# Weight products ahead of the roots of their norms, warm products in the gaps, and own tokens scaled later

## The diff under test

**First stage.** Fourteen warm products instead of eight ahead of the context's first product. Own tiles are scaled beside pairs 4 to 7 instead of 2 to 5 and added at pair 8; `turn` stands at pair 9 instead of 7, `gates` at 12 instead of 11, and four steps of the quantisation of weights one pair later.

**The norms of the last stage (and of batch 0 in the cross stage).** RIN, QNATC and FINAL multiply the centred, unscaled `y` and wait for `centred` alone. The root of the token is applied to their result: on VectorE with the factor 1 - lam for RIN (ScalarE has no part in it now), on ScalarE for QNATC (two half-width copies with a scale per partition), on VectorE for FINAL. For QNATC and FINAL the tokens are put in the partitions, so VARIANCE makes two columns of one number per token (four small products) and the root covers 128x2. VectorE makes the first bf16 part of the queries. The bias of the recurrence is brought in by a second output product with a scan that is computed once in the cross stage (`drift`). The bias of the last block is laid out as rows and loaded with `wp1`, which grows by a fifth.

**The end.** TOKENS transposes x as it is; VectorE copies it out and adds the tanh there, so no transposes come behind the tanh. A new item TANH for both batches stands last, and batch 0's FINAL and TOKENS stand inside the causal loop of batch 1.

**Order.** RIN stands directly behind VARIANCE, ROUT behind the first denominator; batch 0's last scores, value group and two denominators come behind the queries' product, partly behind the transposes of the queries.

**Warm products.** Three new groups of 3, groups of 14 for 8 and 8 for 3, 2 for 4, and the groups of RIN and QNATC go.

```diff
@@ -329,7 +329,7 @@
...
-                warm(8)
+                warm(14)
...
@@ -367,9 +367,9 @@
...
-                    if m == 7:
+                    if m == 9:
                         turn()
-                    if m == 11:
+                    if m == 12:
                         gates()
                     if m >= LAGV and m % 2 == 0:
...
@@ -487,16 +487,16 @@
...
-                    if 2 <= m < 2 + OT:
-                        o = m - 2
+                    if 4 <= m < 4 + OT:
+                        o = m - 4
...
-                    if m == 2 + OT:
+                    if m == 4 + OT:
...
-                    for step in {8: (0,), 9: (1, 2), 10: (3,), 12: (5,)}.get(m, ()):
+                    for step in {9: (0,), 10: (1, 2), 11: (3,), 13: (5,)}.get(m, ()):
                         weights.quantise_up(dve, quantizer, step)
...
@@ -1247,13 +1248,14 @@
...
-    out += down[0:3] + tops(3)[0:2] + down[3:] + [centre] + tops(3)[2:] + [variance, ("CVALUE", (0, 1)), ("CDEN", (0, 0))]
-    out += exps(3)[0] + [r_in] + exps(3)[1] + [r_out] + exps(3)[2]
+    out += down[0:3] + tops(3)[0:2] + down[3:] + [centre] + tops(3)[2:] + [variance, r_in, ("CVALUE", (0, 1)), ("CDEN", (0, 0)), r_out]
+    out += exps(3)[0]
     centre, variance, natural, *stacks = query_items(1)
-    out += [centre, ("CVALUE", (0, 2)), variance, ("CDEN", (0, 1)), natural, ("CVALUE", (0, 3)), ("CDEN", (0, 2))]
-    out += stacks + [("CDEN", (0, 3))]
-    out += causal[0:8] + [("COUT", 0)] + causal[8:17] + norm_items(0, FINISH)[0:1] + causal[17:24] + norm_items(0, FINISH)[1:] + causal[24:]
-    return out + norm_items(1, FINISH) + [(kind, n) for kind in ("FINAL", "TOKENS") for n in range(B)]
+    out += [centre, ("CVALUE", (0, 2)), variance, natural, ("CDEN", (0, 1))] + exps(3)[1] + exps(3)[2]
+    out += stacks + [("CVALUE", (0, 3)), ("CDEN", (0, 2)), ("CDEN", (0, 3))]
+    out += causal[0:8] + [("COUT", 0)] + causal[8:17] + norm_items(0, FINISH)[0:1] + causal[17:24] + norm_items(0, FINISH)[1:]
+    out += last_items(0) + causal[24:]
+    return out + norm_items(1, FINISH) + last_items(1) + [("TANH", n) for n in range(B)]
...
@@ -1362,6 +1366,10 @@
...
+        dve.wait_ge(self.lams, 7)
+        v.tensor_copy(self.hin[0][:, :], lam[:, 3:4].broadcast_to([P, L])).then_inc(self.lams, 1)
+        dve.wait_ge(self.lams, 8)
+        v.tensor_tensor_scan(self.drift[:, :], self.decay[:, :], self.hin[0][:, :], 0.0, ALU.mult, ALU.add).then_inc(self.lams, 1)
 
...
@@ -1474,13 +1482,19 @@
...
-            ins = mm(out[:, 0:L], cm[:, C_MEAN, :], self.sq[n][:, :], start=True, stop=True)
+            if rest[0] == RECUR:
+                ins = mm(out[:, 0:L], cm[:, C_MEAN, :], self.sq[n][:, :], start=True, stop=True)
+            else:
+                for k in range(TPC):
+                    ins = mm(out[:, k:k + 1], self.sq[n][:, tile(k)], cm[:, C_MEAN, 0:1], start=True, stop=True)
         elif kind == "RIN":
-            pe.wait_ge(self.normed, at["VARIANCE", (n, RECUR)])
+            pe.wait_ge(self.centred, at["MEAN", (n, RECUR)])
             ins = mm(out[:, 0:L], wt[:, BW, :], self.y[n][:, :], start=True, stop=True)
         elif kind == "ROUT":
+            pe.wait_ge(self.lams, 9)
+            mm(out[:, 0:L], wt[:, CW, :], self.drift[:, :], start=True, stop=False)
             pe.wait_ge(self.scanned, at["RIN", n])
-            ins = mm(out[:, 0:L], wt[:, CW, :], self.y[n][:, :], start=True, stop=True)
+            ins = mm(out[:, 0:L], wt[:, CW, :], self.y[n][:, :], start=False, stop=True)
         elif kind in ("KNAT", "CVAL"):
...
@@ -1490,11 +1504,11 @@
...
-            pe.wait_ge(self.normed, at["VARIANCE", (n, CAUSAL)])
+            pe.wait_ge(self.centred, at["MEAN", (n, CAUSAL)])
...
-            pe.wait_ge(self.q_split, 5 * at["QNATC", n])
+            pe.wait_ge(self.q_split, 6 * at["QNATC", n])
...
@@ -1544,10 +1558,10 @@
...
-            pe.wait_ge(self.normed, at["VARIANCE", (n, FINISH)])
-            ins = mm(out[:, 0:L], g.w123[:, :], self.y[n][:, :], start=True, stop=True)
+            pe.wait_ge(self.centred, at["MEAN", (n, FINISH)])
+            for k in range(TPC):
+                ins = mm(out[:, tile(k)], self.y[n][:, tile(k)], g.w123[:, :], start=True, stop=True)
         elif kind == "TOKENS":
-            pe.wait_ge(self.last_added, at["FINAL", n])
...
@@ -1595,12 +1609,12 @@
...
-            activation(self.nrs[n][:, :], src[:, 0:L], ACT.Ln, bias=g.eps[:, 0:1]).then_inc(self.n_log, 1)
+            rs, w = (self.nrs[n], L) if rest[0] == RECUR else (self.tok_rs[2 * n + int(rest[0] == FINISH)], TPC)
+            by, eps = (float(HD), g.eps[:, 5:6]) if rest[0] == CAUSAL else (1.0, g.eps[:, 0:1])
+            activation(rs[:, :], src[:, 0:w], ACT.Ln, bias=eps, scale=by).then_inc(self.n_log, 1)
             act.wait_ge(self.n_log, at[kind, key])
-            activation(self.nrs[n][:, :], self.nrs[n][:, :], ACT.Exp, scale=-0.5).then_inc(self.n_rs, 1)
-        elif kind == "RIN":
-            act.wait_ge(self.lams, 7)
-            activation(self.hin[n][:, :], src[:, 0:L], ACT.Identity, scale=self.lam[:, 2:3], bias=self.lam[:, 3:4]).then_inc(self.h_in, 1)
+            activation(rs[:, :], rs[:, :], ACT.Exp, scale=-0.5).then_inc(self.n_rs, 1)
...
@@ -1608,9 +1622,10 @@
...
-            scale = float(HD) ** -0.5
-            activation(self.Qn[n][:, :, :, 0:HD], src[:, 0:L].rearrange("p (t h e) -> p t h e", h=HEADS, e=HD), ACT.Copy, scale=scale)
-            activation(self.qf[n][:, :, :], src[:, 0:L].rearrange("p (t e) -> p t e", e=P), ACT.Copy, scale=scale).then_inc(self.q_nat, 1)
+            act.wait_ge(self.n_rs, at["VARIANCE", (n, CAUSAL)])
+            for k in range(TPC):
+                ins = activation(self.qf[n][:, k, :], src[:, P * k:P * k + P], ACT.Copy, scale=self.tok_rs[2 * n][:, k:k + 1])
+            ins.then_inc(self.q_nat, 1)
...
@@ -1630,10 +1645,9 @@
...
-        elif kind == "FINAL":
-            activation(self.th[n][:, :], src[:, 0:L], ACT.Tanh, bias=g.bias[:, 6:7]).then_inc(self.tanh, 1)
-        elif kind == "TOKENS":
-            copy(self.ostage[n][:, :, :], src[:, 0:L].rearrange("p (t e) -> p t e", e=P)).then_inc(self.staged, 1)
+        elif kind == "TANH":
+            act.wait_ge(self.scaled, at["FINAL", n])
+            activation(self.th[n][:, :], self.th[n][:, :], ACT.Tanh).then_inc(self.tanh, 1)
...
@@ -1681,12 +1695,12 @@
...
-        elif kind == "VARIANCE":
-            dve.wait_ge(self.n_rs, at[kind, key])
-            dve.wait_ge(self.centred, at["MEAN", key])
-            v.tensor_tensor(self.y[n][:, :], self.y[n][:, :], self.nrs[n][:, :], ALU.mult).then_inc(self.normed, 1)
         elif kind == "RIN":
-            dve.wait_ge(self.lams, 7)
+            dve.wait_ge(self.lams, 9)
+            dve.wait_ge(self.made, self.place[kind, key])
+            dve.wait_ge(self.n_rs, at["VARIANCE", (n, RECUR)])
+            v.scalar_tensor_tensor(out=self.hin[n][:, :], in0=src[:, 0:L], scalar=self.lam[:, 2:3], in1=self.nrs[n][:, :],
+                                   op0=ALU.mult, op1=ALU.mult).then_inc(self.h_in, 1)
             dve.wait_ge(self.h_in, at[kind, key])
...
@@ -1708,15 +1722,17 @@
...
+            v.tensor_copy(slot(0), whole).then_inc(self.q_split, 1)
+            dve.wait_ge(self.q_split, i + 1)
...
@@ -1733,8 +1749,20 @@
...
+            dve.wait_ge(self.made, self.place[kind, key])
+            dve.wait_ge(self.n_rs, at["VARIANCE", (n, FINISH)])
+            for k in range(TPC):
+                ins = v.scalar_tensor_tensor(out=self.th[n][:, P * k:P * k + P], in0=src[:, P * k:P * k + P],
+                                             scalar=self.tok_rs[2 * n + 1][:, k:k + 1], in1=g.wp1[:, 4, :], op0=ALU.mult, op1=ALU.add)
+            ins.then_inc(self.scaled, 1)
+        elif kind == "TOKENS":
+            dve.wait_ge(self.made, self.place[kind, key])
+            v.tensor_copy(self.ostage[n][:, :, :], src[:, 0:L].rearrange("p (t e) -> p t e", e=P)).then_inc(self.x_out, 1)
+        elif kind == "TANH":
             dve.wait_ge(self.tanh, at[kind, key])
-            v.tensor_tensor(x, self.th[n][:, :], x, ALU.add).then_inc(self.last_added, 1)
+            dve.wait_ge(self.x_out, at["TOKENS", n])
+            v.tensor_tensor(self.ostage[n][:, :, :], self.th[n][:, :].rearrange("p (t e) -> p t e", e=P), self.ostage[n][:, :, :],
+                            ALU.add).then_inc(self.staged, 1)
...
@@ -1795,8 +1823,8 @@
...
-        WAITS = {("CSHIFT", (0, 0)): 8, ("GATE", (1, 0)): 4, ("HQT", (1, 0)): 3, ("RIN", 1): 2,
-                 ("QNATC", 1): 4, ("QSTACKA", 1): 4, ("VARIANCE", (1, FINISH)): 3}
+        WAITS = {("CSHIFT", (0, 0)): 14, ("GATE", (1, 0)): 2, ("CSHIFT", (0, 1)): 3, ("CEXP", (0, 1, 0)): 3, ("CEXP", (0, 2, 0)): 3,
+                 ("HQT", (1, 0)): 8, ("QSTACKA", 1): 4, ("VARIANCE", (1, FINISH)): 3}
...
```

38 lines of the change are left out of this document (21 added, 17 removed).

## What the kernel has to compute

```
x = x + toeplitz_gate(layernorm(x))            # norm, SiLU projections, causal Toeplitz product over all 16 rows
x = x + cross_attention(layernorm(x), ctx)     # 16 heads, per-head norms of q and k, 1601 context rows
x = x + fp4_ffn(layernorm(x))                  # blockwise FP4 quantise, gate * up, down
x = x + recurrence(layernorm(x))               # h = lam * h + (1 - lam) * (x @ Wb.T + b_b);  h @ Wc.T + b_c
x = x + causal_attention(ctx, ctx, layernorm(x))
x = x + tanh(layernorm(x) @ W1 @ W2 @ W3 + bias)
```

## Baseline

| | us |
|---|---|
| median of three timed runs | 355.66 (353.84, 355.78, 355.66) |
| the profiled execution | 352.07 |
| its span on the slowest core, core 0 | 350.5 |
| spans of the eight cores | 345.6 to 350.5 |
| TensorE busy, core 0 | 297.4 (85%) |
| VectorE busy | 225.4 (64%) |
| ScalarE busy | 217.3 (62%) |
| GpSimd busy | 79.6 (23%) |

### One profiled run, no edit

How to read it: one execution, slowest core, us unless ns; L and a number is a source line. 1 busy time by engine, 2 the same in 40 slices (tenths; PEclk the granted TensorE clock), 3 DMA queues, 4 the chain that set the end, 5 groups by cost and what they waited for, 6 DMA issues and landing times. The chain is left out here.

```text
span 350.5 us, 8927 instructions; the slowest of 8 cores (345.6 to 350.5 us)
## 1 busy us (share of the span) xinstructions
PE 297.4 (85%) x3015; PEld 139.4 (40%) x3015; DVE 225.4 (64%) x448; ACT 217.3 (62%) x358; POOL 79.6 (23%) x149
## 2 busy tenths in 40 slices
PE   7697987789889999999998989989995959888674
PEld 3244665536423333233342333234343425444341
DVE  0478864769888696888768987991338592246321
ACT  2166245565278868778867869877863651653745
POOL 5047137167101030010122152150001020123100
PEclk9679999999999999999999999999999895999997
DMA  6998312220322210000000000000000000000001
GB/s 191 270 308 277 109 61 105 103 106 13 96 91 108 104 77 2 2 1 2 2 3 0 3 3 0 2 3 3 2 0 2 1 2 1 0 2 4 2 1 30
DMA packets 6668, 18.32 MB, mean 52 GB/s; under 512 B 912, under 2 KB 2912, under 8 KB 6624
## 3 DMA queue, kind: packets, MB, share of 16 engines
q1 hardware_dynamic: 6128, 17.59, 15.1%
q10 hardware_dynamic: 496, 0.16, 0.3%
HBM read 15.84 MB, written 1.90 MB: 51 GB/s over the span
## 5 line engine op out<-in xcount | busy, mean ns | idle before, releaser
L1130 DVE TENSOR_REDUCE mpart<-banks 128x2 f32<-128x802 f32 x128 | 122.5, 990 | 23.1 <-PE banks L920 22.1
L1086 ACT ACTIVATE pT<-banks 128x1024 f32<-128x1024 f32 (+1 forms) x104 | 105.8, 1023 | 31.8 <-PE banks L933 30.7
L948 PE MATMUL acc<-pT,v 128*9 128x256 f32 (+1 forms) x832 | 64.4, 381 | 0.2 <-ACT accS L1080 0.2
L920 PE MATMUL banks<-Kst,Qu 64*128 64x401 f16 x256 | 42.1, 335 | 6.9 <-DVE mpart L1130 3.0
L933 PE MATMUL banks<-Qs,Kst 64*128 64x256 bf16 (+1 forms) x416 | 41.0, 274 | 3.9 <-ACT pT L1086 1.8
L933 PEld LDWEIGHTS banks<-Qs,Kst 64*128 64x128 f16 (+1 forms) x416 | 13.0, 95 | 49.3 <-issue 49.3
L920 PEld LDWEIGHTS banks<-Kst,Qu 64*128 64x128 bf16 x256 | 14.0, 93 | 30.1 <-issue 26.8
L1727 DVE TENSOR_REDUCE c_nmax<-lring 128x2 f32<-128x256 f32 (+1 forms) x32 | 15.9, 549 | 8.8 <-PE lring L1432 8.7
L948 PEld LDWEIGHTS acc<-pT,v 128*9 128x9 f32 (+1 forms) x832 | 12.4, 88 | 22.1 <-issue 21.5
L310 PE MATMUL pv<-wvc,xcols 128*128 128x256 f32 x64 | 16.8, 393 | 2.2 <-DVE vs L486 2.2
L486 DVE SCALAR_TENSOR_TENSOR vs<-pv,tscale,bvb 128x256 f32<-128x256 f32 x32 | 13.8, 474 | 6.7 <-PE pv L310 6.4
(11 more groups left out here) (325 smaller groups left out, 474.0 us busy)
## 6 DMA issues: line engine op xcount, KB each, us to landing
Kst<-kscr SPq DMA_DIRECT2D x32, 200.1 KB
xnat<-in_x_rows_dram SPq DMA_DIRECT2D x4, 512.0 KB, 12.5
xcols<-in_x_cols_dram SPq DMA_DIRECT2D x4, 512.0 KB, 15.5
ctxT<-in_ctx_cols_dram SPq DMA_DIRECT2D x2, 800.5 KB, 11.4
kscr<-khl SPq DMA_DIRECT2D x4, 400.2 KB
wt<-in_weights_dram SPq DMA_DIRECT2D x1, 576.0 KB, 16.4
cm<-in_const_mats_dram SPq DMA_DIRECT2D x1, 512.0 KB, 16.1
wp<-in_wp_dram SPq DMA_DIRECT2D x2, 256.0 KB, 11.2
```

What stands on the lines that cost most here:

```text
L920: ins = mm(out[:, o, 0:UCOL], Qu[b][64 * o:64 * o + 64, 2 * q + i, P * half:P * half + P], keys.Kst[b][64 * o:64 * o + 64, 2 * q + i, 400 ...
L948: ins = mm(acc[32 * i:32 * i + HD + 1, 0:L], keys.v9[b][0:r, kt, 4 * q + i, :], pT[s % PBUF][0:r, i % 2, L * (i // 2):L * (i // 2) + L], s ...
L1086: activation(pT[s % PBUF][0:r, :, :], two_banks("SCORES", s)[0:r, :, :], ACT.Exp).then_inc(exp_done, 1)
L1130: v.tensor_reduce(mpart[gr % 2][:, half, 2 * i:2 * i + 2, c], two_banks("PAIR", n)[:, :, 0:UCOL], AX.X, ALU.max)\
```

## A guess before measuring

First stage, constant cross stage, then serial short steps with a clock drop on core 0. Terms sum to 10.2 us, rounded to 10: profiled 352.07 becomes 342, medians lie 3.6 higher, so 345.8 us; range 342.8 to 350.3.

## Measured

New time over old: 0.9746, so faster.

The changed kernel takes **346.66 us** (median of four executions), the kernel before, run beside it, 354.97 us (median, 353.84 to 355.78). The ratio is 0.9746, 95% interval 0.9698 to 0.9794: 2.5% faster, 8.3 us by the medians, against 9.9 us forecast (345.8 from 355.66). The range of 342.8 to 350.3 holds the time. One of the four executions, 361.4 us, had one die at a clock of 0.90; it counts in the median (346.25 without it) and is left out of the ratio.

A forecast was written before the change was run, and what follows sets the result against it.

The forecast's parts named there:

- The recurrence: Batch 1, last stage: weight product directly behind variance product, next centring product at 301.4 instead of 304.28; 2.8 us (2.0 to 2.9).
- The clock: Last stage, hidden transposes to centring product: eight warm products hold the clock, 1.8 us; centring and variance products, 0.7 more.
- hot throughout: Cores like core 6, said to keep full clock, would gain less, but were not the last.
- The first stage: Six more warm products, 0.3 us; own tokens two pairs later, transposes and gates later, removing TensorE stalls, 1.5 (0 to 2.0).
- The final products inside the causal loop: Batch 0's final product and token transposes, moved ahead of scores that ScalarE waits for: -0.3 us (0 to -1.2).
- The table load: Tail: load ends at 345.0, last to arrive before the tanh; rival that it costs more, 347.1 us, chance 0.02.
- The step that failed: the cross stage: Cross stage, constant 201.7 us: batch 0's norm changes hide there; 0 us (-0.4 to +0.4).
- what the first stage saves arrives whole at its end: Cross stage: it lasts the same on a core that enters 1.55 us earlier, so first-stage savings carry through.
- The queries: Batch 1, end of root to VectorE's first split: product already made, shorter roots; 1.5 us (1.0 to 1.9).
- what they displace: Query transposes to first causal scores: a value group and second denominator queued between; -1.1 us (-0.6 to -2.5).
- a sign of being wrong: Prediction wrong if the 289 to 299 clock still reads about 0.5, or the transposes-to-scores gap outgrows the queries' gain.
- The tail: Last centring product to the end: short roots and variance product, earlier table load, two tanh, one add; 1.9 us (1.3 to 2.3).

The follow-up runs named there:

- the keys split: Changed kernel with only 8 of batch 0's 16 key-stack transfers issued in the first stage, the other 8 at the cross stage's start; 345.67 us, ratio 0.9758.
- as the experiment shows: Changed kernel with GpSimd's multiplication of batch 0's second denominator made to wait until VectorE has split batch 1's queries; 346.02 us, ratio 0.9751.
- both fixes: Changed kernel with VectorE's decay steps four steps later and half of batch 0's stacked keys transferred in the cross stage; 344.95 us, ratio 0.9739.

## Review

### Why the forecast came out as it did

**The sum.** The four parts close on the mean core: 1.6 us in the first stage, 2.5 in the clock of the last stage (the kernel with warm products alone), 4.0 in the order of the norms (2.9 + 1.1 - 1.4 + 1.4), less 1.2 in the cross stage: 6.9. The mean span fell by 6.2, with the context 0.6 later in the profile after. The slowest span fell by the same 6.2 us. That the medians say 8.3 is due to the executions that were profiled: 352.07 us is 2.9 us under the median of before, 346.25 us is 0.4 under that of after. Of the four parts the first stage and the clock were each run alone; the 4.0 us of the norms have no run of their own and are read from the phases. The forecast's parts add up to 10.2 us, which taken off 355.66 is 345.5, and not 345.8; nothing hangs on that.

**Right.** The recurrence: 2.9 us for 2.8, by the step as told, the weight product behind the variance product and the root on its result. The clock: 1.00 over the transposes, 3.97 us to the centring product, and the experiment with the old warm products takes it away again. The forecast was wrong to call core 6 hot throughout (its transposes took 1.51 us), so the gain was on all cores. The first stage: TensorE's waits for VectorE at the value pairs (L310) fell from 2.2 to 0.5 us in all on core 0, and the one ahead of the gates is gone. The final products inside the causal loop cost nothing, for 0.3 forecast. The table load is the last to arrive ahead of the tanh:

```profile
337.62 0.26 ACT L1615 ACTIVATE l_tok_rs<-lring,eps 128x2 f32<-128x2 f32 x1 [0.56 <-PE lring L1489]
337.98 0.20 ACT L1617 ACTIVATE l_tok_rs<-l_tok_rs 128x2 f32<-128x2 f32 x1
338.20 1.28 ACT L1861 ACT_TABLE_LOAD   x1
339.49 0.72 ACT L1650 ACTIVATE Kst<-Kst 128x256 f32<-128x256 f32 x2
```

That is core 0, ScalarE, after the change. The load takes 1.28 us and the tanh starts 0.01 us behind it, so of the two costs that the Trainium skill ("ScalarE: Activation LUTs", What ACT_TABLE_LOAD costs) gives, this trace agrees with the one for the load and shows no time for the drain.

**The step that failed: the cross stage.** The forecast had "short steps there hide", with -0.4 to +0.4, and "what the first stage saves arrives whole at its end". It read a constant 201.7 us as a sign of slack. The stage is constant because each core does the same work in it, and part of that work is on its path. The two new VectorE steps, 0.29 and 0.69 us, stand in front of a quantisation that TensorE waits for: 0.5 to 0.7 us. The forecast named the drift's consumer and not what is queued behind the drift on VectorE. The other part stands at the boundary, and no term had it. TensorE was freed earlier than SyncE, whose issuing takes 14.3 to 15.4 us on every core before and after, and had 1.4 us to spare on core 0 before; half of the cores idle longer there. And on five cores the clock fell, for another 0.7 to 1.3 us each (203.16 to 203.50 us against 202.43 to 202.47 in the changed kernel, 203.52 and 203.55 against 202.26 to 202.44 with the keys split). SyncE makes the fall likelier and isn't its whole cause, which stays open.

**The queries and what they displace.** The forecast named as a sign of being wrong that the gap from query transposes to scores grows by more than the queries gain. It came: the gap grew by 3.33 - 1.96 = 1.37 us, the queries gained 1.10. From the second centring product to the first causal scores it is 9.48 us where it was 9.21, so this pair of terms, +1.5 and -1.1 in the sum, lost 0.3 us instead of gaining 0.4. In the gap the value group took its 0.79 us. The denominators took 1.24 (four products, 306.28 to the next product at 307.52) where one group of two took 0.49 before: 0.75 more for 0.5 forecast. 0.7 us of the sum are missing here and 1.2 in the cross stage. That the time still lies within 0.9 us of the forecast is in part luck: the forecast took its gain off 355.66 us, and the kernel before, run beside the changed one, took 354.97.

**Mis-sized terms.** The queries gave 1.1 us for 1.5: 0.48 of it is the cast beside GpSimd, as the experiment shows; without it the gain is 1.57. The tail gave 1.5 for 1.9. The forecast had the load start 2.5 us behind the last centring product; it starts 338.20 - 335.36 = 2.84 behind it (before: 3.06), which is 0.3 of the 0.4 us missed. The first root is 0.26 us for 0.47, but its product waits for the squares and is hardly shorter, 0.58 for 0.67:

```profile
335.36 0.67 PE L1482 MATMUL lring<-xT,cm 128*128 128x256 f32 x2 [0.68 <-DVE xT L1697]
335.87 0.81 PE L1836 MATMUL lwarm<-identb 128*128 128x512 bf16 x3
336.95 0.58 PE L1489 MATMUL lring<-cm,l_sq 128*128 128x1 f32 x4 [0.27 <-ACT l_sq L1609]
```

Four products of one column cost nearly what two of 256 do; the forecast counted 0.15 us less and a pair of roots shorter by 0.4, and got 0.09 and 0.43 less the new 0.27 of wait.

### What to carry to other kernels

Fill is worth placing where the trace shows that the clock falls, on all cores and not on one: eighteen more warm products in the right gaps gave 2.5 to 4 us here, and four on the wrong side of one value group, or ahead of one weight product, cost 0.7 to 0.9 us. A stage whose length doesn't vary isn't a stage with slack; before an instruction is added to an engine in it, look at what stands behind it on that engine's list and who waits for that. When one engine reaches a boundary sooner, look up which engine reaches it next, the issuing of transfers included, and judge such fixes by the phases of all cores when the slowest is set by when its first data arrive.

### What the runs showed that was not expected

TensorE's clock fell on some cores and not on others after the same products and the same idle of 1.76 us (two of eight with the keys split, four of eight with both fixes, four of eight with the old first stage, none in the kernel before), and on none once the idle was filled. With a longer idle it fell on 21 of 24. A core that has kept its clock through the first third of the last stage sometimes loses it later, at 318 or 319 us, for 1.5 us of time; which condition decides is open. One multiplication on GpSimd held a VectorE cast of 0.29 us for 0.48 us more, to about its own end.
